# One kernel, two moves: where blank rows are written to the expert lists, and the order of POOL's work in the last batch

### Which function is being tuned?

```python
# B=8 batches, N=1024 tokens, D=128, H=4 heads, EX=8 experts, HID=512, top 2
h   = layernorm(x)
q, k, v = h @ Wq.T + bq, h @ Wk.T + bk, h @ Wv.T + bv
s   = clip(q @ k.T / sqrt(32), -10, 10)            # per head, keys in 8 chunks of 128
s   = where(adj == 0, -10, s)
ctx = sum over the chunks j of softmax(s[:, :, j]) @ v[j]    # softmax inside each chunk
x   = x + layernorm(ctx @ Wo.T + bo + h) * gamma + beta
y   = layernorm(x)
top_w, top_i = top_k(y @ Wg + bg, 2); top_w = softmax(top_w)
out = x + sum over the 2 chosen experts e of top_w[e] * (gelu(y @ W1[e] + b1[e]) @ W2[e] + b2[e])
```

### What was edited?

In the attention phase only the first list's blank rows are written, experts 0, 2, 4, 6 on SyncE's queue and 1, 3, 5, 7 on ScalarE's. The second list's (and those of `mid_scratch`) are written by SyncE in the expert phase, one expert after each of the row loads 12 to 19; `fill_i` moves to the shared tensors so that it is still there. In the tail, POOL's 16 row transfers of batch 6, before two in each of the units 5 to 9 and 13 to 15, are now six in unit 7, one in 11, one in 12 and eight from 13 on; POOL's sums of the context (`accumulate`) of units 13, 14, 15 stand in units 5, 6 and 7. `blank_rows` becomes a function of the module. Signatures and calls that only pass other arguments are left out.

```diff
@@ -49,10 +49,11 @@
           14: ("yT", 1), 15: ("gate", 0)}
 
 LISTING = (5, 6, 7, 8, 9, 13, 14, 15)
+TAIL_LISTING = {7: range(0, 6), 11: range(6, 7), 12: range(7, 8), 13: range(8, 2 * T)}
 NEXT = ("xT", "q", "k", "v")
 
 
-def attention_phase(nc, a, sorted_dram, mid_dram, blank, expert_of, list_tile, ident, shared, weights, w_in):
+def attention_phase(nc, a, sorted_dram, blanked, expert_of, list_tile, ident, shared, weights, w_in):
 
 
     with ExitStack() as ctx:
@@ -106,7 +107,7 @@
 
         hot = sb("hot", [P, T + 1, 2 * EX], BF16)
         pos, slot_f = sb("pos", [P, T, 2 * EX]), sb("slot_f", [P, T, 2])
-        fill, fill_i = sb("fill", [P, 2, EX]), sb("fill_i", [P, 2, EX], I32)
+        fill, fill_i = sb("fill", [P, 2, EX]), shared["fill_i"]
 
         slot = [sb("slot0_sb", [P, T, 2], I32), shared["slot1"]]
 
@@ -272,13 +274,6 @@
             def load_res(b):
                 sp.dma_start(x_res[:, :, :], x_v[b]).then_inc(res_loaded, 16)
 
-            def blank_rows(k, first, tiles, done):
-                dst = [(sorted_dram[0], a["blank"][:, 0:2 * D + 2])] if k == 0 else \
-                    [(sorted_dram[1], a["blank"][:, D + 2:ROW]), (mid_dram, a["blank"][:, 0:D])]
-                for dram, src in dst:
-                    rows_ = dram[bass.ds(first, tiles * P), :].rearrange("(n p) c -> p n c", p=P)
-                    sp.dma_start(rows_, src.unsqueeze(1).to_broadcast([P, tiles, src.shape[1]])).then_inc(done, 16)
-
             def load_adj(j):
                 sp.wait_ge(adj_hot, j - 1)
                 sp.dma_start(adj_buf[j % 2], adj_v[j].rearrange("p (t d) -> p t d", t=T)).then_inc(adj_in[j % 2], 16)
@@ -295,8 +290,7 @@
             for dst, name in CONST_LATE:
                 sp.dma_start(dst[:], a[name]).then_inc(late_in, 16)
 
-            for k in range(2):
-                blank_rows(k, EX * CAP, EX - 1, tail_blank)
+            blank_rows(sp, a, first_rows + second_rows, EX * CAP, EX - 1, tail_blank)
             load_res(0)
 
             def body(b, par, first=False, last=False):
@@ -331,10 +325,9 @@
             for dst, name in weights["probs"]:
                 sp.dma_start(dst, a[name]).then_inc(w_in, 16)
             sp.wait_ge(fill_ready, 1)
-            for k in range(2):
-                for e in range(EX):
-                    first = sp.value_load(fill_i[0:1, k, e:e + 1], min_val=0, max_val=EX * CAP - P)
-                    blank_rows(k, first, 1, (first_blank, blank)[k])
+            for e in range(0, EX, 2):
+                first = sp.value_load(fill_i[0:1, 0, e:e + 1], min_val=0, max_val=EX * CAP - P)
+                blank_rows(sp, a, first_rows, first, 1, first_blank)
             sp.wait_ge(tail_blank, 16 * 3)
             sp.wait_ge(first_blank, 16 * EX)
 
@@ -622,6 +615,10 @@
                 make_cap(j)
             bodies(act, body)
             gap_exp(B - 1)
+            act.wait_ge(fill_ready, 1)
+            for e in range(1, EX, 2):
+                first = act.value_load(fill_i[0:1, 0, e:e + 1], min_val=0, max_val=EX * CAP - P)
+                blank_rows(act, a, first_rows, first, 1, first_blank)
 
 
         @block.vector
@@ -957,10 +954,12 @@
                         if s - 1 in PIECES and PIECES[s - 1][0] in ("q", "k"):
                             kind, half = PIECES[s - 1]
                             low(b + 1, int(kind == "k"), half)
-                    if has(b, 2):
-                        if s in LISTING:
-                            list_entries(b - 2, par, 2 * LISTING.index(s))
-                            list_entries(b - 2, par, 2 * LISTING.index(s) + 1)
+                    if has(b, 2) and not tail and s in LISTING:
+                        list_entries(b - 2, par, 2 * LISTING.index(s))
+                        list_entries(b - 2, par, 2 * LISTING.index(s) + 1)
+                    if tail and s in TAIL_LISTING:
+                        for n in TAIL_LISTING[s]:
+                            list_entries(b - 2, par, n)
 
             pool.wait_ge(const_in, CONSTS * 16)
             step(pool.memset(minus_half[:, :], -0.5))
@@ -977,6 +976,14 @@
             pool.wait_ge(listed[1], 16 * (2 * T * (B // 2) - T))
 
 
+def blank_rows(queue, a, drams, first, tiles, done):
+
+    for dram, cols in drams:
+        src = a["blank"][:, cols]
+        queue.dma_start(dram[bass.ds(first, tiles * P), :].rearrange("(n p) c -> p n c", p=P),
+                        src.unsqueeze(1).to_broadcast([P, tiles, src.shape[1]])).then_inc(done, 16)
+
+
 def sort_rows(pool, sorted_dram, slot, rows, t, k):
 
     cols = slice(0, 2 * D + 2) if k == 0 else slice(D + 2, ROW)
@@ -1018,7 +1025,7 @@
         ps_x, ps_y = ([pb(f"{n}{i}") for i in range(2)] for n in ("ps_xT", "ps_y"))
         ps_h = [[pb(f"ps_h{i}{half}") for half in range(2)] for i in range(2)]
 
-        last_listed = sem("last_listed")
+        last_listed, blank = sem("last_listed"), sem("blank")
         rows_in = [sem(f"rows_in{r}") for r in range(RG)]
         mid_in = [sem(f"mid_in{r}") for r in range(RG)]
         scattered = [sem(f"scattered{r}") for r in range(RG)]
@@ -1058,6 +1065,9 @@
 
             for n in range(TP):
                 load_rows(n, tile_at(n))
+                if RG <= n < RG + EX:
+                    first = sp.value_load(shared["fill_i"][0:1, 1, n - RG:n - RG + 1], min_val=0, max_val=EX * CAP - P)
+                    blank_rows(sp, a, second_rows, first, 1, blank)
             sp.wait_ge(last_listed, 16 * T)
             sp.wait_ge(blank, 16 * 2 * EX)
             first = [tile_at(n) for n in range(TP, TP + RG)]
@@ -1230,8 +1240,10 @@
             "table": [(cut(TP), "tile_no"), (cut(2, TP), "tile_base"), (cut(EX, EX), "lower"), (cut(2, EX), "slot0"),
                       (cut(EX, HB), "b1T")]}
         a = a | {"W1": a["W1"].rearrange("e p h -> p e h"), "W2": a["W2"].rearrange("e (m p) d -> p e m d", p=P)}
-        attention_phase(nc, a, sorted_dram, mid_dram, blank, expert_of, list_tile, ident, shared, weights, w_in)
-        expert_phase(nc, a, sorted_dram, mid_dram, blank, expert_of, list_tile, ident, shared, weights, w_in, out)
+        blanked = ([(sorted_dram[0], slice(0, 2 * D + 2))],
+                   [(sorted_dram[1], slice(D + 2, ROW)), (mid_dram, slice(0, D))])
+        attention_phase(nc, a, sorted_dram, blanked, expert_of, list_tile, ident, shared, weights, w_in)
+        expert_phase(nc, a, sorted_dram, mid_dram, blanked[1], expert_of, list_tile, ident, shared, weights, w_in, out)
 
 
 def kernel(**inputs):
```

More of the change, by code:

```diff
@@ L164, in attention_phase @@
         adj_buf = [plane(buf, 0).bitcast(I32) for buf in xy]
+        first_rows, second_rows = blanked
         tile_no, tile_base, lower, slot0 = (dst for dst, _ in weights["table"][:4])
@@ L990, with expert_phase @@
 POOL_STEPS = 2 * 13
-def expert_phase(nc, a, sorted_dram, mid_dram, blank, expert_of, list_tile, ident, shared, weights, w_in, out):
+def expert_phase(nc, a, sorted_dram, mid_dram, second_rows, expert_of, list_tile, ident, shared, weights, w_in, out):
     with ExitStack() as ctx:
@@ L1207, in build @@
         ident = ctx.enter_context(nc.sbuf_tensor("ident", [P, P], F32))
-        w_in, blank = (ctx.enter_context(nc.semaphore(name)) for name in ("w_in", "blank"))
+        w_in = ctx.enter_context(nc.semaphore("w_in"))
         shared = {name: ctx.enter_context(nc.sbuf_tensor(name, shape, dt)) for name, shape, dt in (
             ("probs", [P, RING, H, NQ], F32), ("x_in", [P, T, D], F32),
-            ("full", [P, 2, NQ], F32), ("xy1", [P, T, ROW], F32), ("slot1", [P, T, 2], I32))}
+            ("full", [P, 2, NQ], F32), ("xy1", [P, T, ROW], F32), ("slot1", [P, T, 2], I32), ("fill_i", [P, 2, EX], I32))}
         w = shared["probs"][:, :, :, :].rearrange("p r h n -> p (r h n)")
```

### What does the profiler show before the change?

How to read it: one execution, slowest core, us unless ns; L and a number is a source line. 1 busy time by engine, 2 the same in 40 slices (tenths; PEclk the granted TensorE clock), 3 DMA queues, 4 the chain that set the end, 5 groups by cost and what they waited for, 6 DMA issues and landing times. The chain is left out here.

```text
span 1044.9 us, 23278 instructions
## 1 busy us (share of the span) xinstructions
PE 855.5 (82%) x6326; PEld 562.0 (54%) x6326; DVE 722.9 (69%) x1891; ACT 647.1 (62%) x1306; POOL 609.4 (58%) x635
## 2 busy tenths in 40 slices
PE   2079999899899889789889889832099999899996
PEld 1024444444344444344444434421099999899996
DVE  2167888788788787698698698634157777577664
ACT  3368697687687687577677767511055566465563
POOL 2303466378668668558658747784255555465554
PEclk9569999999999999899989999955589999999999
DMA  5853304314413413404404401441443343333341
GB/s 166 218 117 81 82 22 106 77 36 120 110 36 107 123 32 109 126 24 117 125 1 119 125 1 39 123 148 38 114 131 102 101 111 89 92 104 106 98 113 31
DMA packets 82128, 97.14 MB, mean 93 GB/s; under 512 B 14640, under 2 KB 65467, under 8 KB 82001
## 3 DMA queue, kind: packets, MB, share of 16 engines
q1 hardware_dynamic: 71088, 72.19, 27.0%
q0 software_dynamic: 10048, 22.18, 6.5%
q10 hardware_dynamic: 864, 1.25, 0.4%
HBM read 40.90 MB, written 25.98 MB: 64 GB/s over the span
## 5 line engine op out<-in xcount | busy, mean ns | idle before, releaser
L651 DVE SCALAR_TENSOR_TENSOR probs<-ps_s,cap 128x1024 f32<-128x1024 f32 x256 | 304.5, 1216 | 70.5 <-PE ps_s L420 45.4
L506 ACT ACTIVATE probs<-probs 128x1024 f32<-128x1024 f32 x256 | 262.6, 1053 | 68.0 <-DVE probs L651 66.6
L1147 ACT ACTIVATE hidT<-ps_h,b_now 128x128 f32<-128x128 f32 x568 | 161.9, 368 | 111.9 <-PE ps_h L1107 88.0
L420 PE MATMUL ps_s<-q_stack,k_stack 128*128 128x512 f32 x512 | 168.8, 447 | 47.8 <-DMA k_stack<-ctx_n 27.9
L899 POOL TENSOR_TENSOR ctx_n<-ctx_n,prod 128x512 f32<-128x512 f32 x112 | 144.7, 1292 | 46.1 <-DVE prod L673 41.5
L1107 PE MATMUL ps_h<-xT,w_now 128*128 128x128 f32 x1136 | 152.7, 278 | 3.5 <-DVE xT L1166 3.5
L1117 PE MATMUL ps_y<-probs,hidT 128*128 x1136 | 151.6, 277 | 0.1
L1107 PEld LDWEIGHTS ps_h<-xT,w_now 128*128 128x128 f32 x1136 | 140.6, 195 | 3.7 <-DVE xT L1166 3.7
L439 PE MATMUL ps_d<-probs,place 128*32 128x512 f32 x1024 | 135.9, 603 | 7.1 <-ACT den_sb L518 7.1
L430 PE MATMUL ps_c<-probs,v_sb 128*32 128x512 f32 x1024 | 141.3, 625 | 0.1
L1117 PEld LDWEIGHTS ps_y<-probs,hidT 128*128 128x128 f32 x1136 | 139.1, 193 | 0.8 <-issue 0.6
(11 more groups left out here) (136 smaller groups left out, 1033.6 us busy)
## 6 DMA issues: line engine op xcount, KB each, us to landing
q_stack<-part SPq DMA_DIRECT2D x128, 128.0 KB
k_stack<-part SPq DMA_DIRECT2D x112, 128.0 KB
rows<-sorted_scratch SPq DMA_DIRECT2D x71, 129.0 KB, 2.1
rows<-sorted_scratch SPq DMA_DIRECT2D x71, 65.0 KB, 1.8
rows<-mid_scratch SPq DMA_DIRECT2D x71, 64.0 KB, 1.9
x_in<-x_dram SPq DMA_DIRECT2D x8, 512.0 KB, 4.1
x_res<-x_dram SPq DMA_DIRECT2D x8, 512.0 KB, 4.9
xy<-adjT_dram SPq DMA_DIRECT2D x6, 512.0 KB, 4.2
```

What stands on the lines that cost most here:

```text
L420: last = pe.matmul(ps_s[hp][:, n, :], k_stack[par][:, h, j * P:(j + 1) * P], q_stack[par][:, h, half * NQ:(half + 1) * NQ], start=True, st ...
L506: act.activation(buf, buf, ACT.Exp).then_inc(probs_ready, 1)
L651: dve.scalar_tensor_tensor(out=probs[:, u % RING, 2 * hp:2 * hp + 2, :], in0=ps_s[hp][:, :, :], scalar=-CLIP, in1=c, op0=ALU.max, op1=ALU. ...
L1147: act.activation(hidT[:, n % 2, m, :], ps_h[n % 2][m // 2][:, m % 2 * P:m % 2 * P + P], ACT.Gelu, bias=b1_now[:, n % 4, m:m + 1]).then_inc ...
```

### How long did it take before?

| what | value |
|---|---|
| median of 3 runs | 1051.54 us (1050.54 to 1053.79) |
| the profiled execution: its own time, and its span | 1046.65 us, 1044.9 us |
| mean granted clock of TensorE | 0.926 |
| busy share of the span: PE, DVE, ACT, POOL | 82%, 69%, 62%, 58% |
| granted clock 680 to 760 us | 0.50 |
| PE busy 700 to 760 us | 8.21 of 60 us |
| PE busy 770 to 900 us | all |

### Did it help?

Faster: a run takes 1.8% less time than it did.

The kernel went from 1051.04 us (median of four runs, 1047.99 to 1053.79) to 1030.59 us (four runs, 1030.33 to 1031.25): 20.45 us less, ratio 0.9821, 95% interval 0.9803 to 0.984, that is 16.8 to 20.7 us. Run once more on another occasion, the changed kernel took 1030.76 us beside 1047.94 us of the kernel before: 17.2 us less, ratio 0.9827 (0.9799 to 0.9855). The profiled execution took 1031.25 us with a span of 1029.2 us.

The account below looks back on a forecast made before the run. Two stretches bound the kernel: context sums waiting for POOL in the last batch, and SyncE's blanks in the list stage. 5.5 + 12.3 = 17.8 us, from 1051.5 to 1033.7 us; range 1029.5 to 1038.5.

Parts of the forecast that it names:

- "5.5 us" from POOL's order in the tail: Last batch: with context sums ahead of row transfers, the last sum ends near 690.6, not 696.3; norm starts 5.5 us sooner.
- the transfers put later: Tail: POOL's postponed row transfers fit into its waits for ACT and DVE, or stand ahead of the last batch's slots.
- "What ends last is then the landing of POOL's last transfer.": List stage: POOL's last transfer, issued near 738.1 with 2.7 us to land, ends it near 741 in place of 754.2.
- "12.3 us" for the list stage: Moving the second list's blanks off the path and using two queues for the first list saves 12.3 us before the experts.
- 0.8 us set aside for two queues competing with POOL's transfers: List stage: some 0.8 us more for two queues issuing beside POOL's, allowed for within the 12.3 us.
- "should end the eight of the first list before POOL's own transfers": List stage: two queues finish the first list's eight blanks before POOL's transfers; size given only within the 12.3 us.
- "A pair and its load take about 2.7 us ... eight pairs cost 6.4 us of lead ... that lead is 10.9 us, and it holds.": Expert loads on SyncE: 2.7 us against 1.9 us a tile, eight pairs cost 6.4 of 10.9 us lead; it holds.
- The way to a loss: Experts: late blank pairs starve TensorE over a dozen tiles, clock 1.2 GHz, some 22 us lost, 1056 us; slower 0.02.

### Why was the prediction right in its sum, and which step of it missed?

The prediction was 1033.7 us, from 5.5 us in the tail and 12.3 us in the list stage, and 1030.59 us was measured, inside its range of 1029.5 to 1038.5.

The main cause of the outcome is the second list's sixteen blank writes (one per expert into the list and one into `mid_scratch`). SyncE issued them one after the other behind the first list's, and the expert phase could not open before. With them moved into the expert phase, the list stage, from the cast of the experts' fill to the first row load of the expert phase, went from 29.4 to 16.4 us. With all first-list blanks left on one queue and only the second list moved, it was 16.55 us, so the move does it. The tail, from the rstd of the first half (a norm's reciprocal standard deviation in the last batch) to that cast, gave 5.5 us more.

- **"5.5 us" from POOL's order in the tail.** Right: 5.48 us less from the rstd to the cast. With the old order put back alone, that stretch was 38.31 us again, as in the kernel before (38.35). Four row transfers of 1.28 us stood between the rstd and the last context sum, which TensorE waited for. The last sum now ends 2.8 us behind the rstd in place of 8.5, and the next norm starts 10.55 us behind it in place of 16.08; the transfers put later found room.
- **"What ends last is then the landing of POOL's last transfer."** Right: with two extra sums on POOL, so that this transfer left 5.3 us later, the stage grew by 5.25 us.
- **"12.3 us" for the list stage.** 13.0 us measured. Of the 0.8 us set aside for two queues competing with POOL's transfers most was not needed. The first list's blanks were issued in 4.6 us, and SyncE's wait for them ended 3.7 us before the phase opened; with all eight on one queue it still ended 1.2 us before. That two queues "should end the eight of the first list before POOL's own transfers" is true, but they bring nothing.
- **"A pair and its load take about 2.7 us ... eight pairs cost 6.4 us of lead ... that lead is 10.9 us, and it holds."** This step missed. The lead is the time by which a row load is ahead of the transpose of its tile, and a pair is the two second-list blanks of one expert. From the load of tile 12 to that of tile 20, with the eight pairs between, SyncE took 26.6 us against 15.2 us for eight tiles: 3.3 us a tile and not 2.7, and 11.4 us of lead in place of 6.4. The load of tile 12 was 12.8 us ahead of its transpose and 2.35 us were needed for landing, so 10.4 us were there, and TensorE lost 1.1 us. The term that was too small is the load: a pair took about 2.1 us (755.32 to 757.39), near what was assumed, but from a load to the next issue it was 1.1 us (757.39 to 758.50) and not the 0.7 that 2.7 us leaves beside a pair of 2.0. The trace of before had it: its first row loads left at 755.60 and 756.76, 1.2 us apart. Five traces have the pairs behind the loads 12 to 19. Four show a gap, of 0.6 to 1.5 us; the fifth, the changed kernel's second, has none, with 25.85 us in place of 26.6 between the same two loads. With the pairs behind every third load there is none, nor in the two kernels that blank nothing among the loads (0.1 us or less). Whether the gap costs the kernel time is not shown: the kernel with the pairs behind every third load has a ratio to before of 0.9824, the changed kernel 0.9821 and 0.9827.
- **The way to a loss**, a starved TensorE at 1.2 GHz over a dozen tiles: the starvation did come, but over two tiles only, and the granted clock stayed at 1.00 (2.4 GHz) from 750 to 800 us, so it never had that price. The forecast had the lead hold with 4.5 us to spare, and it ran out at the last pair; that this cost no more than 1.1 us is luck and not foresight.

The stages give 18.4 us, 0.6 us over the forecast 17.8, and the medians 20.45. The rest is not of the change as far as the traces tell: the changed kernel had 17.2 us in its second comparison, the kernel before moved between medians of 1047.2 and 1051.0 us, and the attention phase, the same code in all, reached the rstd anywhere from 686.0 to 692.3 us.

Would two queues have done without the move? With twelve blanks on each queue, and the second list's landing waited for only in the expert phase, the list stage took 20.07 us against 16.44 (and 29.4 before), so halving the issue alone gives 9.3 of the 13.0 us, and the move the rest. The DMA share stood at 1.12 to 1.14 from 730 to 738 us, against 0.56 and then 0.10 in the changed kernel at the same distance from the cast. POOL's transfers, issued just as early, opened the next phase 7.2 us later and not 3.5. The Trainium skill, page "DMA: Bandwidth & Descriptors", section "Issuing engines are not separate DMA queues", says that DMAs started by different engines run on the same 16 DMA engines, and that several issuers save only issue time. These runs agree: with the first list alone the second queue halved the issue (4.6 us against 9.8 us for eight blanks) and changed the stage by 0.1 us; with both lists all blanks were issued 14.4 us behind the cast in place of 28.0, while those of 65 and 64 KB took 5.5 and 5.6 us to land in place of 2.4 and 2.6.

### What carries over to other kernels?

At a barrier between two phases, ask of each DMA ahead of it whether the next phase needs it at once; what it needs half a phase later belongs behind the barrier; more queues were here only part of a substitute (9.3 of 13.0 us). Work put among the loads of a ring of buffers was paid here in the issuer's time: measure the issue interval of the whole group, compare it with the time of a tile, and spread it so that the ring never runs down. Ahead of a serial tail, let an engine do what others wait for before its transfers.

### What did the runs show of the hardware?

- A blank of 129 KB from DRAM to DRAM left SyncE about every 1.3 us (eight in 9.84 us on one queue) and the pairs of 65 and 64 KB every 2.0 us, in issues of 0.53 us; between row loads a pair and its load took 3.1 to 4.1 us. Issue, not bandwidth, set the list stage of the kernel before: the DMA share was 0.33 while SyncE issued the second list (742 to 754 us).
- DMA landings stretched from 2.4 and 2.6 us to 5.5 and 5.6 us for blanks of the same size, with both queues and POOL issuing and a DMA share of 0.94 to 1.14.
- The boundary between the passes cost 9.98 to 12.62 us in nine traces, twice with the same kernel (9.98 and 12.47). TensorE stood still there in all of them. Of those two traces of one kernel the first had a granted clock of 1.00 from 884 to 895 us and the second 0.71 (0.50, that is 1.2 GHz, from 890 to 895). Eight of the products L1117 behind the stand took 1.16 us in the first and 2.08 us in the second.
